# Context turns, weight turns and context norms moved out of an opening stage into the layers

**Profiler page.** How to read it: one execution, slowest core, us unless ns; L and a number is a source line. 1 busy time by engine, 2 the same in 40 slices (tenths; PEclk the granted TensorE clock), 3 DMA queues, 4 the chain that set the end, 5 groups by cost and what they waited for, 6 DMA issues and landing times. The chain is left out here.

```text
span 3310.2 us, 51277 instructions
## 1 busy us (share of the span) xinstructions
PE 3017.2 (91%) x18052; PEld 2764.3 (84%) x18052; DVE 1862.4 (56%) x4433; ACT 1675.2 (51%) x4143; POOL 973.7 (29%) x791
## 2 busy tenths in 40 slices
PE   4579999999789988899999999989999999999699
PEld 4568988998678867799998999978999999999587
DVE  5368989888555665444545445554545455454531
ACT  2368888888444553344444444424444444444250
POOL 0123333232111202234344334331343434433200
PEclk8689999999899988899999999989999999999799
DMA  7543233321466547533434344346434344333111
GB/s 277 173 96 101 81 102 81 99 77 48 127 175 171 159 125 196 154 103 95 116 100 107 97 104 114 84 130 171 119 96 120 83 108 112 88 95 84 31 52 55
DMA packets 328777, 372.92 MB, mean 113 GB/s; under 512 B 197532, under 2 KB 248904, under 8 KB 328528
## 3 DMA queue, kind: packets, MB, share of 16 engines
q1 hardware_dynamic: 328528, 369.68, 41.0%
HBM read 277.54 MB, written 92.06 MB: 112 GB/s over the span
## 5 line engine op out<-in xcount | busy, mean ns | idle before, releaser
L2371 DVE TENSOR_TENSOR wide_pc_l<-wide_C,wide_pc_h 128x448 fp32r<-128x448 f32 x256 | 159.8, 625 | 366.5 <-ACT wide_pc_h L2017 366.3
L2157 PE MATMUL wide_A<-wide_ctx_h,wide_wk_l 128*128 128x376 f32 x1024 | 349.4, 341 | 4.6 <-DVE wide_wk_l L2332 4.6
L2157 PE MATMUL wide_A<-wide_ctx_l,wide_wk_h 128*128 128x376 f32 x1024 | 346.3, 338 | 0.0
L2157 PE MATMUL wide_A<-wide_ctx_h,wide_wk_h 128*128 128x376 f32 x1024 | 345.3, 337 | 0.0
L2345 DVE SCALAR_TENSOR_TENSOR wide_k_l<-wide_A,wide_vecs,wide_k_h 128x375 fp32r<-128x375 f32 x256 | 155.4, 607 | 332.2 <-ACT wide_k_h L1986 332.0
L872 DVE CUSTOM_DVE_ANT_0 gqa_probs<-gqa_S,gqa_mask 112x375 f32<-112x375 f32 x512 | 278.6, 544 | 93.3 <-PE gqa_S L708 90.8
L585 ACT ACTIVATE gqa_probs<-gqa_probs,gqa_neg_max 112x375 f32<-112x375 f32 x512 | 310.0, 605 | 16.5 <-DVE gqa_neg_max L872 16.4
L2143 PE MATMUL wide_C<-wide_pt_h,wide_nat_l 125*128 125x448 f32 x768 | 286.2, 373 | 30.1 <-DVE wide_pc_l L2371 27.4
L1986 ACT ACTIVATE wide_k_h<-wide_A,wide_vecs 128x375 fp32r<-128x375 f32 x256 | 146.9, 574 | 315.8 <-PE wide_A L2157 313.6
L716 PE MATMUL gqa_T<-ident,gqa_probs 112*125 112x112 f32 x1536 | 261.3, 279 | 41.7 <-ACT gqa_probs L585 23.9
L716 PEld LDWEIGHTS gqa_T<-ident,gqa_probs 112*125 112x125 f32 x1536 | 233.4, 191 | 78.2 <-ACT gqa_probs L585 43.6
(11 more groups left out here) (393 smaller groups left out, 8269.0 us busy)
## 6 DMA issues: line engine op xcount, KB each, us to landing
wide_ctx_raw<-ctx_transposed SPq DMA_DIRECT2D x64, 752.0 KB, 4.7
wide_nat_raw<-in_ctx SPq DMA_DIRECT2D x64, 750.0 KB
wide_q<-wide_queries SPq DMA_DIRECT2D x64, 448.0 KB, 13.4
mha_k_s<-mha_keys SPq DMA_DIRECT2D x96, 188.0 KB, 3.3
wide_queries<-wide_pt_h SPq DMA_DIRECT2D x64, 224.0 KB, 2.9
wide_queries<-wide_pt_l SPq DMA_DIRECT2D x64, 224.0 KB, 3.5
wide_o<-wide_appended SPq DMA_DIRECT2D x64, 224.0 KB, 6.2
gqa_ctx_raw<-ctx_transposed SPq DMA_DIRECT2D x16, 752.0 KB, 4.4
```

Of the source, the lines that this page charges most:

```text
L2157: last = pe.matmul(A[t % 2][:, 0:KEYS], l[:, c, cols], r[:, c, :], start=c == 0 and k == 0, stop=c == DC - 1 and k == 2)
L2371: vec.tensor_tensor(w_pc_l[:, c, :, cols], C[c % 2][:, 0:4 * L].rearrange("p (j l) -> p j l", j=4), w_pc_h[:, c, :, cols], ALU.subtract).t ...
```

**Old kernel.**

| What | Before |
|---|---|
| median of three runs | 3307.38 us (3300.77 to 3308.96) |
| the profiled execution: its time, its span | 3311.98 us, 3310.2 us |
| TensorE busy, share of the span | 91% |
| VectorE, ScalarE, GpSimd | 56%, 51%, 29% |
| moved in the first fortieth of the span | 277 GB/s |
| 400 to 700 us, in the grouped stage: TensorE, VectorE, ScalarE busy | 291.96, 260.19, 251.52 of 300 us |

**Task.**

```python
def grouped(x, ctx, mask):                  # layers 0 and 1
    q, k, v = x @ Wq + bq, ctx @ Wk + bk, ctx @ Wv + bv
    attn = softmax(q @ k.T / 4 + mask)      # 32 heads of 16, 8 key heads
    y = (attn @ v) @ Wo + bo + x
    return (y - mean(y)) * rsqrt(var(y) + 1e-6) * gamma + beta

def gated(x, ctx):                          # layer 2
    a = (ctx - mean(ctx)) * rsqrt(var(ctx) + 1e-5) * ln_gamma + ln_beta
    Q, K, V = x @ Wq.T, a @ Wk.T, a @ Wv.T
    out = (softmax(Q @ K.T * 32 ** -0.5) @ V) @ Wo.T     # 16 heads of 32
    return x + tanh(gate) * out
```

**Patch.** The opening stage is gone. Within the first grouped layer TensorE turns context 0 and 1 ahead of the first step and context n + 2 in slots 6, 8, 10 and 12 of step n, all four quarters through bank E; ScalarE copies each quarter, and VectorE takes the row statistics in slots 8, 10, 11 and 12. The turned context is used from where it is, and stored for later layers; so are the row statistics. In the second grouped layer two of the sixteen blocks of gated weights are turned in slots 6 and 12 of each step. In the gated layer GpSimd norms the loaded context (three operations a quarter) ahead of its split. Some buffers shrink to make room: one query buffer instead of two (queries 1 and 3 use the output's), a smaller layout of the values; the rows of the second half of the first layer and some of the queries have other slots.

```diff
-        prepare_context(nc, a, scratch_ctx, scratch_norm, scratch_w, X, ident, minus_half)
-        gqa_attention(nc, a, scratch_ctx, X, ident, minus_half)
-        gated_attention(nc, a, scratch_norm, scratch_w, X, ident)
+        gqa_attention(nc, a, scratch_ctx, scratch_stat, scratch_w, X, ident, minus_half)
+        gated_attention(nc, a, scratch_ctx, scratch_stat, scratch_w, X, ident)
...
-VW = KVH * P - 96
+VW = 2 * 416
...
+        context_slots, weight_slots = (6, 8, 10, 12), (6, 12)
+        def context_bank(n, c):
+            return (Sb[0], Sb[1], A, R)[c] if n == 0 else (R, A)[c % 2] if n == 1 else E
...
+            load_rows(0)
+            sp.dma_start(X[:, 0:4], a["x"][0:4].rearrange("b l d -> l b d")).then_inc(x_landed[0], 16)
             load_wq(0)
...
             load_kv(0)
-            load_context(0)
...
+            load_bv(0)
+            load_bo(0)
+            store_context(0)
+            load_rows(1)
             load_mask(0)
-            load_bo(0)
+            sp.dma_start(X[:, 4:B], a["x"][4:B].rearrange("b l d -> l b d")).then_inc(x_landed[1], 16)
+            store_statistics(0)
             for u in range(4):
                 store_queries(u)
             store_keys(0)
             for t in range(4):
                 load_stacks(0, t)
-            load_context(1)
+            store_context(1)
+            store_statistics(1)
+            load_rows(2)
             load_wo(0, 0)
             load_norm(0)
...
+            def context(n, c):          # TensorE
...
+                    take("E", ctx_made, 4 * n + c + 1)
+                if c == 0:
+                    for u in range(2):
+                        pe.wait_ge(nat_landed[u], 16 * n + 16)
+                for t in range(3):
+                    last = pe.transpose(context_bank(n, c)[:, t * KT:(t + 1) * KT], nat[:, t, c * P:(c + 1) * P],
+                                        ident[0:KT, 0:KT])
+                last.then_inc(ctx_turned, 1)
+            def gated_weights(f):
+                take("E", w_copied, f + 1)
+                pe.wait_ge(w_landed, 16 * f + 16)
+                for t in range(DC):
+                    last = pe.transpose(E[:, t * P:(t + 1) * P], stage_kv[:, 0, t, :], ident[:])
+                last.then_inc(w_turned, 1)
...
+            def context(n, c):          # ScalarE
+                act.wait_ge(ctx_turned, 4 * n + c + 1)
+                if n >= 1:
+                    act.wait_ge(ctx_lo, 4 * (n - 1) + c + 1)
+                    act.wait_ge(ctx_stored, 16 * n)
+                act.activation(ctx_raw[:, c, 0:S], context_bank(n, c)[:, 0:S], ACT.Copy).then_inc(ctx_made, 1)
...
+            def row_statistics(n, t):   # VectorE
...
+                vec.bn_stats(ctx_stats[:], nat[:, t, :]).then_inc(rows_stat, 1)
+                vec.wait_ge(rows_stat, 3 * n + t + 1)
+                vec.bn_aggr(ctx_moments[:, t], ctx_stats[:]).then_inc(rows_moment, 1)
...
             load_weights(0)             # gated layer
+            load_context(0)
...
             load_weights(1)
-            load_context(0)
...
+            def norm_context(n, c):     # GpSimd, gated layer
...
+                rows = ctx_raw[:, c, 0:S]
+                pool.tensor_tensor(rows, rows, row_stat[:, 0], ALU.mult).then_inc(scaled_rows, 1)
+                pool.wait_ge(scaled_rows, 4 * n + c + 1)
+                pool.tensor_tensor(rows, rows, row_stat[:, 1], ALU.subtract).then_inc(centred, 1)
+                pool.wait_ge(centred, 4 * n + c + 1)
+                pool.tensor_scalar(rows, rows, gamma[:, c:c + 1], beta[:, c:c + 1], ALU.mult, ALU.add).then_inc(normed, 1)
...
             for c in range(DC):
+                norm_context(0, c)
                 split_context(0, c)
+            for c in range(DC):
+                norm_context(1, c)
             for c in range(DC):
                 split_context(1, c)
             for n in range(B):
-                for c in range(3):
-                    if n + 2 < B:
+                if n + 2 < B:
+                    for c in range(DC):
+                        norm_context(n + 2, c)
+                    for c in range(3):
                         split_context(n + 2, c)
```

More of the change, by code:

```diff
@@ L334, in turn_bank @@
         def turn_bank(k):
-            return (T[0], T[1], O, E)[k] if k < 4 else A if k in late_rows else E
+            return (T[0], T[1], O, E)[k] if k < 4 else A
         def query_bank(u):
@@ L340, in window, with value_spots @@
         def window(t, kv):
-            start = VW * t + P * kv - 32 * (kv % 4)
+            start = VW * t + 416 * (kv // 4) + 96 * (kv % 4)
             return slice(start, start + P)
+        def value_spots(t, half):
+            start = VW * t + 416 * half
+            skip = min(start, 96)
+            return v_s[:, start - skip:start - skip + 4 * P].rearrange("k (h w) -> k h w", w=P)[:, :, skip:skip + 32]
         def ago(n, s, back):
@@ L347, in ago, with query_parts @@
             return m // NH, m % NH
+        (ident_made, ctx_turned, ctx_made, ctx_stored, rows_stat, rows_moment, rows_var, rows_rstd, rows_made, stat_stored,
+         w_landed, w_turned, w_copied, w_stored, pad_cleared) = (sem(n) for n in (
+             "ident_made", "ctx_turned", "ctx_made", "ctx_stored", "rows_stat", "rows_moment", "rows_var", "rows_rstd",
+             "rows_made", "stat_stored", "w_landed", "w_turned", "w_copied", "w_stored", "pad_cleared"))
+        nat_landed = [sem(f"nat_landed{u}") for u in range(2)]
+        x_landed = [sem(f"x_landed{u}") for u in range(2)]
+        context_slots, weight_slots = (6, 8, 10, 12), (6, 12)
+        def context_bank(n, c):
+            return (Sb[0], Sb[1], A, R)[c] if n == 0 else (R, A)[c % 2] if n == 1 else E
+        def query_parts(u):
+            return (o_h[:, 0], o_l[:, 0]) if u in (1, 3) else (q_h[:], q_l[:])
         block = ctx.enter_context(nc.Block())
@@ L386, in load_bo, with load_rows, store_context, store_statistics @@
                 sp.dma_start(bo[:], rows_of(name(i, "bo"), L)).then_inc(bo_landed, 16)
+            def load_rows(n):
+                if n >= 1:
+                    sp.wait_ge(ctx_turned, 4 * n)
+                    sp.wait_ge(rows_stat, 3 * n)
+                src = a["ctx_2048"][n].rearrange("(t p) d -> p t d", p=KT)
+                sp.dma_start(nat[0:L], src[0:L]).then_inc(nat_landed[0], 16)
+                sp.dma_start(nat[L:KT], src[L:KT]).then_inc(nat_landed[1], 16)
+            def store_context(n):
+                if n == 0:
+                    sp.wait_ge(pad_cleared, 1)
+                sp.wait_ge(ctx_made, 4 * n + 4)
+                sp.dma_start(scratch_ctx[n], ctx_raw[:].rearrange("p c k -> p (c k)")).then_inc(ctx_stored, 16)
+            def store_statistics(n):
+                sp.wait_ge(rows_made, n + 1)
+                for part in range(2):
+                    sp.dma_start(scratch_stat[n, part].rearrange("(t p) -> p t", p=KT), ctx_rows[:, part],
+                                 allow_slow_non_contiguous=True).then_inc(stat_stored, 16)
             def load_context(n):
-                if n >= 1:
-                    sp.wait_ge(ctx_lo, 4 * n)
+                sp.wait_ge(ctx_lo, 4 * n)
+                sp.wait_ge(ctx_stored, 16 * B)
                 sp.dma_start(ctx_raw[:].rearrange("p c k -> p (c k)"), scratch_ctx[n % B]).then_inc(ctx_landed, 16)
+            def load_gated(f):
+                if f == 0:
+                    sp.wait_ge(wk_lo, LAYERS)
+                    sp.wait_ge(wv_lo, LAYERS)
+                else:
+                    sp.wait_ge(w_turned, f)
+                w = a["L2_xattn_" + ("Wq", "Wk", "Wv", "Wo")[f // 4]].rearrange("(t p) d -> p t d", p=P)
+                sp.dma_start(stage_kv[:, 0], w[:, :, f % 4 * P:(f % 4 + 1) * P]).then_inc(w_landed, 16)
+            def store_gated(f):
+                sp.wait_ge(w_copied, f + 1)
+                sp.dma_start(scratch_w[f // 4, f % 4 * P:(f % 4 + 1) * P, :], stage_kv[:, 1].rearrange("p c k -> p (c k)"))\
+                  .then_inc(w_stored, 16)
+            def load_bv(i):
+                if i:
+                    sp.wait_ge(v_taken, B)
+                sp.dma_start(bv[:], name(i, "bv").rearrange("(o d) -> o d", o=1).broadcast_to([KT, P])).then_inc(bv_landed, 16)
             def load_mask(n):
@@ L400, in store_queries @@
                 sp.wait_ge(q_lo, u + 1)
-                for part, src in enumerate((q_h, q_h, q_l)):
+                high, low = query_parts(u)
+                for part, src in enumerate((high, high, low)):
                     sp.dma_start(q_dram[i, 4 * quad:4 * quad + 4, part, :, g, :].rearrange("b p l -> p b l"),
-                                 src[:, u % 2, :].rearrange("p (b l) -> p b l", b=4).bitcast(F32))\
+                                 src.rearrange("p (b l) -> p b l", b=4).bitcast(F32))\
                       .then_inc(q_stored[u % 2], 16)
@@ L457, in _ @@
                     load_wo(1, 0)
+                if n + 2 < B:
+                    store_context(n + 2)
```

(136 more changed lines are left out.)

244 lines of the change are left out of this document (58 added, 186 removed).

**Predicted.** The opening stage was taken as bounded by loads and handoffs, the grouped layers by TensorE. Terms -93 + 24 + 10 + 5 + 8 = -46 us gave 3261 us, range 3233 to 3290.

**After the run.** The edit hardly moved the run time (+0.25%).

| | Before | After |
|---|---|---|
| median of nine runs | 3307.95 us (3300.77 to 3314.78) | 3316.47 us (3313.23 to 3323.33) |
| ratio after to before, 95% interval | | 1.0025 (1.0014 to 1.0037) |
| profiled execution: time, span | 3311.98, 3310.2 us | 3313.85, 3312.1 us |

The account below looks back on a forecast made before the run.

Parts of the forecast that it names:

- The head: Start of the kernel: without the opening stage, a cold grouped start puts the first score at about 58 us, 93 us earlier.
- The turns on TensorE: Grouped layers: turning six contexts (72 transposes) and the gated weights (64, 9.3 us) on TensorE adds about 24 us.
- The handoffs of the one bank and VectorE's row statistics: Grouped layers: bank E refilled four times a step behind a ScalarE copy, and row statistics on VectorE, add 10 us.
- Wo is now issued behind a context store, the statistics and a row load, 5 us more: First grouped step: ScalarE, already waiting 22.7 us for Wo, waits 5 us more because of transfers issued ahead of it.
- The first keys of the gated stage: Gated layer: GpSimd's three extra passes cost up to 12 us before these keys, earlier context load returns about 4; 8 us.
- Later contexts are normed while TensorE works on others: Gated layer after the first context: GpSimd's norm is hidden behind TensorE's work, so the sum adds nothing for it.
- The way to a slower end: Bank E stalls of 2 us at 40 refills, normed contexts 4 us late in eight gated steps: about 3360 us; slower 0.05.

**Why the prediction was wrong.**

The forecast was 46 us faster, 3261 us. It came out at 3316.47 against 3307.95 us, slower by 0.25%. The main cause: the 97 us that the missing opening stage gives are eaten by two things, each of a few microseconds a step. One is a scattered 3 KB store of row statistics ahead of the keys' store in the same queue: leaving out seven of the eight stores made the changed kernel about 44 us faster. The other is GpSimd's norm, which holds up the first two contexts of the gated stage and later a 0.6 us copy that TensorE waits for: norming one column instead of 375 made the kernel about 41 us faster. By the profiles the norm costs 31 us in the gated stage, 13 of them ahead of the first and second keys and 17 in the last three of the eight steps, behind the copy; only the 8 us ahead of the first keys had been forecast.

- The head: forecast 93 us earlier, with the first score at about 58 us. It came at 53.90 us, 96.9 us earlier. Right; from the row transposes to the first score it took 44.3 us, as before.
- The turns on TensorE, forecast at 24 us: right, or a little high. In the second grouped layer, which turns the gated weights, 8.7 us of the lead were lost, against a forecast of 9.3. With the statistics store out of the keys' way, the fourth to sixth step, with a context turned in each, were 1.3 to 2.0 us longer than before.
- The handoffs of the one bank and VectorE's row statistics, forecast at 10 us: too high. The 1.3 to 2.0 us a step hold them too. TensorE waited 7.0 us for copies out of a bank in the first 240 us, and 0.3 us with seven stores left out. The whole grouped stage then lost 17.4 us of its lead, where turns and handoffs together had been put at 34.
- "Wo is now issued behind a context store, the statistics and a row load, 5 us more": this is the step that failed. The new transfers were priced once, for Wo in the first step, and that delay didn't come (ScalarE waited 22.1 us for Wo, 22.7 before). What the sum put at nothing is the keys: in each of the first six steps the statistics store stands ahead of the store of the next keys. In the fifth step the keys then landed so late that the queue waited 9.6 us for them, where it waited 2.1 us with the store moved back, and the scores waited 5.9 us. The fourth to sixth step took 49.8 to 50.7 us instead of 41.9 to 43.0. Moving the store behind the next step's key loads gave 26 us; taking seven stores away gave 44, and the first six steps then lost 7.6 instead of 58.5 us.
- The first keys of the gated stage, forecast 8 us later by GpSimd's three passes: they lost 8.8 us of the lead. The size is right, by two terms that were both too large: GpSimd began 1.3 us sooner after the start of the stage, not 4, and from there to the keys it took 10.0 us longer, not 12.
- "Later contexts are normed while TensorE works on others": this failed too. It isn't true of the second context, for which TensorE waited 13.0 us at once (2.3 at most before); its keys lost another 12 us of the lead, 4.9 of them by the passes. From the third context on it is true of the contexts, but not of the engine's order: the norm (11.2 us) and three splits (4.5 us) stand ahead of the copy of the softmax reciprocals in GpSimd's program. The copy came within 1 us of the start of the reciprocals before, and 5.1 to 7.2 us after it in six steps now; the last three steps, told from keys to keys, took 41.1 to 44.3 us instead of 36.5. The gated stage lost 38.7 us in place of 8; with the norm on one column it lost 8.0.
- The way to a slower end was named in part: normed contexts late by 4 us in all eight gated steps is 32 us. The norm did cost 31, but it is luck that these are close: 8 of them were in the sum already, and of the rest most came by the late copy and in three steps, not in eight. The other half, stalls at each refill of the bank, didn't happen; the store took its place.

The account of the changed kernel, by the profiles: -96.9, +50.9 for the store (58.5 less the 7.6 that stayed without it), +7.6 for turns and the rest in the first six steps, +10.3 for the rest of the grouped stage, +38.7 in the gated stage, -8.7 behind it; together +1.9 us, the difference of the two spans. The medians differ by 8.5 us. The two losses aren't quite independent: with seven stores left out the gated stage lost 47.5 us, so that 50.9 us gained ahead of it became 44 at the end; why it lost more wasn't found.

What stays open: with the norm on one column TensorE still waited 10.9 us once for the second context of the gated stage. There GpSimd began 9.0 us after the issue of the context's load, just when the load of the statistics had landed, where it had begun 4.9 us after the issue before; the twelve short passes then took 3.4 us ahead of the first split. Together that is about the 6.9 us by which this step was longer than before; that a load issued earlier would win them back wasn't tried. Of the 8.7 us that come back behind the gated stage, 7.5 do so in the unchanged wide stage; all the changed kernels gained there (7 to 12 us), and it is not explained. That the store's many small packets hold up the keys' packets is argued from the packet count, the order of the queue, and the 38 GB/s that DMA engines busy for 0.97 of the time moved behind them; why these packets are slow isn't known. Shown are the count, the late landing, and that both place and number of the stores set the time. That the copy's place behind the norm is the cost is read from the trace: no run put it ahead.

**What to carry to other kernels.**

Price a new transfer by its number of separate pieces and by what stands behind it in its queue, in every step in which it returns, and not by its bytes alone. Before giving a half-idle engine more work, look in its program order for the short operation that another engine waits for, and put the new work behind it. When a large gain vanishes, follow the lead over the kernel before from landmark to landmark: it tells in which stage it went before any theory is needed.

**What the runs showed of the hardware.**

A store of 3 KB in 750 pieces cost more than the 752 KB context store beside it: with only the large one ahead, the last key store let the queue go on 2.2 us after its issue, with the small one between them 9.7 us after. In a window of 3 us of that wait the DMA engines were busy for 0.97 of the time and moved 38 GB/s; without the small store, while the row load and the keys' store were under way, 0.99 and 288 GB/s. The Trainium skill, page "DMA: Bandwidth & Descriptors", section "Queues, rings and completion order", says that each DMA engine takes the descriptors of a queue in their order; the late landing of the keys behind the statistics fits that.

A short idle stretch cost more than itself: in the fifth step of the grouped stage TensorE had nothing under way from 292 to 295 us and the granted clock was 0.60 there and 0.50 in the next 3 us (the level of 1.2 GHz), where a score took 0.66 us instead of 0.40. In that step the matmuls' busy time was 42.71 us at a granted clock of 0.93, against 40.54 us at 1.00 in the kernel with the store moved back.

On GpSimd a pass with two inputs over 128x375 values took 1.01 to 1.02 us, the pass with one input and two columns 0.73 us. The Trainium skill, page "GPSIMD Engine Reference", section "4.1 Engine selection", puts elementwise work with two inputs at about twice VectorE's time there; here the nearest on VectorE, a pass with two inputs over 128x376 values in the same stage, took 0.55 us, which makes 1.8 to 1.9, so the trace roughly agrees.
